# An attention kernel's score banks: two PSUM banks to three, and the row-sum accumulator from PSUM to SBUF

**Profiler page.** How to read it: one execution, slowest core, us unless ns; L and a number is a source line. 1 busy time by engine, 2 the same in 40 slices (tenths; PEclk the granted TensorE clock), 3 DMA queues, 4 the chain that set the end, 5 groups by cost and what they waited for, 6 DMA issues and landing times.

```text
span 3720.8 us, 60161 instructions
## 1 busy us (share of the span) xinstructions
PE 3496.1 (94%) x15304; PEld 2079.9 (56%) x15304; DVE 2235.9 (60%) x3567; ACT 1815.4 (49%) x3073; POOL 2285.8 (61%) x1732
## 2 busy tenths in 40 slices
PE   6999999999999989999899999999999999999974
PEld 5555565556555565555655556555565556555542
DVE  6666366654666556664666646666466665666543
ACT  4444454445545555454554445454455545544531
POOL 2666556664666737777466665776556665666732
PEclk9999999999999999999999999999999999999986
DMA  4000120002222242222422223222232224122278
GB/s 136 11 13 8 45 69 21 20 16 91 83 71 74 69 134 64 70 70 69 128 77 76 76 73 104 77 76 73 93 106 75 76 63 121 50 77 71 66 233 266
DMA packets 215667, 296.93 MB, mean 80 GB/s; under 512 B 79537, under 2 KB 80049, under 8 KB 215473
## 3 DMA queue, kind: packets, MB, share of 16 engines
q1 hardware_dynamic: 215472, 294.70, 26.6%
HBM read 185.60 MB, written 83.89 MB: 72 GB/s over the span
## 4 chain that ended last, share of the span: by engine, by line
PE 79%; DVE 9%; issue 6%; ACT 2%; DMA 2%; POOL 1%; DVEq 0%; ACTq 0%; SPq 0%; POOLq 0%
PE sum_bank L1061 25%; PE max_bank L874 12%; PE score_bank L939 11%; PE score_bank L941 10%; DVE tile_max L712 6%; PE score_bank L904 4%; PE side_bank L904 3%; PE side_bank L992 3%; ACT probs L576 1%; PE side_bank L1007 1%; PE side_bank L952 1%; PE side_bank L892 1%; PE side_bank L954 1%; PE side_bank L1009 1%; DVE cqueries L778 1%
## 5 line engine op out<-in xcount | busy, mean ns | idle before, releaser
L463 POOL TENSOR_TENSOR pool_total<-pool_total,probs 128x512 f32<-128x512 f32 x1408 | 1808.1, 1284 | 737.9 <-ACT probs L576 660.6
L712 DVE TENSOR_REDUCE tile_max<-max_bank 128x1 f32<-128x512 f32 (+1 forms) x1920 | 1295.7, 689 | 869.9 <-PE max_bank L874 837.2
L576 ACT ACTIVATE probs<-score_bank 128x512 f32<-128x512 f32 x2048 | 1203.6, 599 | 1074.1 <-PE score_bank L941 1038.9
L1061 PE MATMUL sum_bank<-probs,values 128*64 128x512 f32 x4096 | 935.4, 598 | 0.0
L939 PE MATMUL score_bank<-queries,keys_high 128*128 (+1 forms) x2048 | 859.8, 420 | 43.7 <-ACT probs L576 30.8
L874 PE MATMUL max_bank<-keys_high,search_q 128*128 128x512 f32 x1792 | 815.7, 456 | 17.2 <-DVE tile_max L712 1.6
L941 PE MATMUL score_bank<-queries_shift,keys_low 128*128 128x512 f32 x2048 | 815.6, 398 | 0.0
L1061 PEld LDWEIGHTS sum_bank<-probs,values 128*64 128x64 f32 x4096 | 271.2, 136 | 531.4 <-issue 473.0
L874 PEld LDWEIGHTS max_bank<-keys_high,search_q 128*128 128x128 f32 x1792 | 338.9, 189 | 359.2 <-DVE tile_max L712 160.0
L939 PEld LDWEIGHTS score_bank<-queries,keys_high 128*128 128x128 f32 x2048 | 390.6, 191 | 225.2 <-ACT probs L576 114.1
L941 PEld LDWEIGHTS score_bank<-queries_shift,keys_low 128*128 128x128 f32 x2048 | 390.3, 191 | 71.7 <-issue 3.3
(11 more groups left out here) (158 smaller groups left out, 3206.6 us busy)
## 6 DMA issues: line engine op xcount, KB each, us to landing
x_in<-in_x SPq DMA_DIRECT2D x64, 1024.0 KB, 5.7
resid<-in_x SPq DMA_DIRECT2D x56, 1024.0 KB, 5.5
out<-resid SPq DMA_DIRECT2D x56, 1024.0 KB, 4.4
search_q<-queries SPq DMA_DIRECT2D x64, 256.0 KB, 3.0
lat_in<-lat_scratch SPq DMA_DIRECT2D x120, 128.0 KB, 3.1
mix_in<-lat_scratch SPq DMA_DIRECT2D x112, 128.0 KB, 3.2
mix_in<-clat_scratch SPq DMA_DIRECT2D x112, 128.0 KB, 3.3
queries_shift<-queries SPq DMA_DIRECT2D x64, 128.0 KB, 4.4
```

Source lines behind the costliest of these rows:

```text
L463: nc.gpsimd.tensor_tensor(pool_total[:, :], pool_total[:, :], probs[:, t % NE, :], ALU.add)\
L576: nc.scalar.activation(probs[:, t % NE, :], score_bank[t % 2][:, :], ACT.Exp).then_inc(probs_ready, 1)
L712: nc.vector.reduce_max(out, searched[:, :], AX.X).then_inc(max_taken, 1)
L1061: mm(sum_bank[half, :], values[:, u, :], probs[:, u % NE, :], start=u < 2, stop=u >= KEYTILES - 2).then_inc(probs_used, 1)
```

**Timings so far.**

- median of 3 executions: 3,722.34 us (3,720.2 to 3,724.22)
- the profiled execution's own time / its span: 3,722.62 us / 3,720.8 us
- mean granted TensorE clock: 0.975 of full speed
- PE matmuls busy: 3,496.1 us, 94%
- VectorE (DVE) busy: 2,235.9 us, 60%
- ScalarE (ACT) busy: 1,815.4 us, 49%
- GpSimd (POOL) busy: 2,285.8 us, 61%
- chain that ended last, by engine: PE 79%, DVE 9%, issue 6%, ACT 2%, DMA 2%, POOL 1%

**Task.**

```python
th = conv1x1(feature_map, w_theta).reshape(B, L, HW)      # B = 8, L = 64, HW = 4096
ph = conv1x1(feature_map, w_phi).reshape(B, L, HW)
g = conv1x1(feature_map, w_g).reshape(B, L, HW)
lat = casual_attention(th, ph, g).reshape(B, L, H, W)     # softmax(q k^T) v
sa_out = gamma_sa * conv1x1(lat, w_o) + feature_map
enc = conv1x1(sa_out, w_theta).reshape(B, L, HW)
lat2 = casual_attention(enc, phi_c, phi_c).reshape(B, L, H, W)   # phi_c: 256 concepts
out = gamma_moca * conv1x1(lat2, w_o) + sa_out
```

**Change tried.** A third score bank takes the PSUM bank that VectorE accumulated its share of the row sums in; that sum now lies in a new SBUF buffer, `dve_total`. Tile t uses bank t % 3, scores run four tiles ahead, and the wait before a score names the tile that last held its bank. The searches and the shift row of the next block are one step earlier. The first searches and the tail's output use the third score bank where they used `total_bank`.

```diff
-LEAD = 3
+LEAD = 4
+NS = 3
-SHIFT_STEP = 27
-SEARCHED = [min(SEARCHES, -(-(t + 1) * SEARCHES // 26)) for t in range(KEYTILES)]
+SHIFT_STEP = 26
+SEARCHED = [min(SEARCHES, -(-(t + 1) * SEARCHES // 25)) for t in range(KEYTILES)]
...
+        dve_total = sb("dve_total", [PART, BLOCK])
...
-        score_bank = [bank(f"score_bank{i}") for i in range(2)]
+        score_bank = [bank(f"score_bank{i}") for i in range(NS)]
-        total_bank = bank("total_bank")
-        first_search_bank = max_bank + [sum_bank, total_bank]
+        first_search_bank = max_bank + [sum_bank, score_bank[2]]
-        tail_out_banks = [score_bank, [sum_bank, total_bank]]
+        tail_out_banks = [score_bank[0:2], [sum_bank, score_bank[2]]]
...
-                nc.scalar.activation(probs[:, t % NE, :], score_bank[t % 2][:, :], ACT.Exp).then_inc(probs_ready, 1)
+                nc.scalar.activation(probs[:, t % NE, :], score_bank[t % NS][:, :], ACT.Exp).then_inc(probs_ready, 1)
...
-                    if t == SHIFT_STEP + LEAD - 1 and not last:
+                    if t == SHIFT_STEP + 2 and not last:
                         copy_shift(b, j + 1, 1 - parity)
...
-                    nc.vector.tensor_tensor(total_bank[:, :], probs[:, DVE_TILES[0] % NE, :],
+                    nc.vector.tensor_tensor(dve_total[:, :], probs[:, DVE_TILES[0] % NE, :],
                                             probs[:, DVE_TILES[1] % NE, :], ALU.add).then_inc(probs_added, 2)
...
-                nc.vector.tensor_tensor(total_bank[:, :], total_bank[:, :], probs[:, t % NE, :], ALU.add)\
+                nc.vector.tensor_tensor(dve_total[:, :], dve_total[:, :], probs[:, t % NE, :], ALU.add)\
...
-                nc.vector.tensor_tensor(total[:, :], total_bank[:, :], pool_total[:, :], ALU.add)\
+                nc.vector.tensor_tensor(total[:, :], dve_total[:, :], pool_total[:, :], ALU.add)\
...
-                mm(score_bank[t % 2][:, :], keys_high[:, t * PART:(t + 1) * PART], queries_flat[:, q_cols(b, j)],
+                mm(score_bank[t % NS][:, :], keys_high[:, t * PART:(t + 1) * PART], queries_flat[:, q_cols(b, j)],
...
                     for t in range(LEAD):
-                        if t >= 2:
-                            pe.wait_ge(probs_ready, kb * KEYTILES + t - 1)
+                        if t >= NS:
+                            pe.wait_ge(probs_ready, kb * KEYTILES + t - NS + 1)
                         score(b, 0, t, 0)
...
-                        pe.wait_ge(probs_ready, n + LEAD - 1)
+                        held = t + LEAD - NS if ahead < KEYTILES else max(
+                            u for u in range(KEYTILES) if u % NS == (ahead - KEYTILES) % NS)
+                        if ahead < KEYTILES + NS:
+                            pe.wait_ge(probs_ready, kb * KEYTILES + held + 1)
+                        else:
+                            pe.wait_ge(probs_ready, (kb + 1) * KEYTILES + ahead - KEYTILES - NS + 1)
```

More of the change, by code:

```diff
@@ L937, in score @@
             def score(b, j, t, parity):
-                mm(score_bank[t % 2][:, :], keys_high[:, t * PART:(t + 1) * PART], queries_flat[:, q_cols(b, j)],
+                mm(score_bank[t % NS][:, :], keys_high[:, t * PART:(t + 1) * PART], queries_flat[:, q_cols(b, j)],
                    start=True, stop=False)
-                mm(score_bank[t % 2][:, :], keys_low[:, t * PART:(t + 1) * PART], queries_shift[:, parity, :],
+                mm(score_bank[t % NS][:, :], keys_low[:, t * PART:(t + 1) * PART], queries_shift[:, parity, :],
                    start=False, stop=True).then_inc(scores_ready, 1)
```

**After the run.** Run time went up by 4.5%.

| | before | after |
|---|---|---|
| median | 3,723.28 us (4 executions) | 3,889.32 us (3,885.64 to 3,900.28, 4 executions) |
| ratio | | 1.0451, 95% interval 1.0428 to 1.0474 |
| profiled execution's own time / its span | 3,722.62 / 3,720.8 us | 3,888.15 / 3,886.3 us |
| mean granted TensorE clock | 0.975 | 0.960 |
| PE / VectorE / ScalarE / GpSimd busy | 3,496.1 / 2,235.9 / 1,815.4 / 2,285.8 us | 3,533.5 / 2,379.1 / 1,775.3 / 2,383.6 us |

What follows compares the result with a forecast made beforehand. The prediction took TensorE as the bound, its matmuls standing at 3,496.1 of 3,720.8 us. Its terms, 80 - 30 - 11 - 4 = 35 us gained, gave 3,688 us, range 3,645 to 3,722 us.

Steps and rivals of the forecast that it cites:

- the price of the denser searches: Packing 32 searches into 25 steps instead of 26: one more double step in 56 blocks, 0.2 us each, 11 us lost.
- a change from PSUM to SBUF leaves an addition as long as it was: VectorE's row-sum additions: 690 ns with one PSUM operand, 1,226 ns for 1,024 columns in SBUF, so nothing gained by moving.
- strongest way to slower: VectorE gives back all 80 us, SBUF additions are held up beside GpSimd: about 3,737 us; chance of any slowdown over 0.2%: 0.11.
- The gain from the third bank: Score and value-sum weight loads wait 172.4 us; some 120 us removed, part hidden behind running matmuls, so about 80 us gained.
- VectorE giving it back: Steps with an addition overfill VectorE, so about 30 of the 80 us return as longer waits for search banks.
- The shift chain: From shift matmul to next block's first score: the copy and two exponentials where one stood, 4 us lost.

**Why the prediction was wrong.**

The prediction was a gain of 35 us, from 3,723 to 3,688 us. The measured outcome is a loss of 166 us, to 3,889.3 us.

**The main cause is where one search falls.** `SEARCHED` with 25 in place of 26 does not only add a double step, it moves the others: they fall in steps 0, 4, 8, 13, 17, 21 before, and in 0, 3, 7, 10, 14, 17, 21 after. The double of step 14 stands behind VectorE's step 13, with an addition and then the two maxima of the concept attention, which take 1.28 us together. With two search banks, the search of step 15 needs the first maximum of step 14. So TensorE stands idle for 1.8 us a block, and in 34 of the 56 blocks its granted clock then drops to 0.50, the 1.2 GHz level, for about 3.4 us, in which the next value sums run slowly. Moving this one search from step 14 to step 13 in the changed kernel brought it from 3,889.3 to 3,732.0 us, 157 of the 166 us, with nothing else altered. Moving one search from step 13 to step 14 in the kernel before, with its two banks and its sum in PSUM, made it 3,873.2 us. The 157 us divide, by the mean granted clock of the two spans, into about 58 us of clock (3,886.3 x 0.040 = 155 us of full speed lost, against 3,735.4 x 0.026 = 97 us; 34 stretches of 3.4 us at half speed come to the same) and about 99 us of standing (56 pauses of some 1.9 us would be 107).

**The step that failed** was the price of the denser searches: "Packing 32 searches into 25 steps instead of 26 makes one more double step in 56 blocks, some 0.2 us each: 11 us". It counted the double steps and gave each a flat price. A double in step 14 costs about 3.0 us a block more than one in step 13, since VectorE takes the maxima in its program's order, behind the two of the concept attention. In place of 11 us this term measured 157. The rows were there: the concept maxima took 1.28 us at a stretch in the profile before, beside the value sums that hid them, and both step lists can be written down from the formula.

**That a change from PSUM to SBUF leaves an addition as long as it was** did not hold either. The prediction took the same time for both, from a subtraction wholly in SBUF that took 1,226 ns for 1,024 columns; 63 of its 64 starts had 0.17 us or less left of a GpSimd operation, and the one with 0.80 us left took 1,880 ns. In the changed kernel the later additions took 1,086 ns in the mean, for 693. From the start and end of all 448: 293 began while a GpSimd operation was under way, and 261 of these ended 546 to 553 ns after that operation did; the other 155 took 686 ns. One such case, in the timeline of the changed kernel:

```profile
199.55 2.97 POOL L464 TENSOR_TENSOR pool_total<-pool_total,probs 128x512 f32<-128x512 f32 x2
...
200.17 1.23 DVE L754 TENSOR_TENSOR dve_total<-dve_total,probs 128x512 f32<-128x512 f32 x1
```

The first of the two GpSimd additions (usually 1,286 ns) ends at about 200.84 us, the VectorE addition at 201.40. GpSimd was held up in turn: 332 of its 1,408 additions took over 1,330 ns, for 8 in the kernel before, nearly all of them begun while VectorE added. With the PSUM accumulator the 384 later additions took 681 to 700 ns, though 212 of them began beside GpSimd; a row maximum of the same tile, with one SBUF input, took 674 to 689 ns. The profile before already held the effect, in the first addition of a block, whose two inputs are both tiles of `probs` in SBUF:

```profile
L749 DVE TENSOR_TENSOR total_bank<-probs x64: 689/690/1249, 101.1 to 3514.1; 128x512 f32<-128x512 f32 x64
```

The 8 of these 64 that began beside GpSimd took 987 to 1,249 ns and ended 556 or 557 ns after its operation. The prediction had this mechanism in its strongest way to slower, as a hold-up beside GpSimd, but that way came to 3,737 us, with a chance of 0.11 for all that is slower. This is what the Trainium skill, SBUF — State Buffer, in "Who interferes with whom" says: a VectorE instruction with two SBUF inputs and a GpSimd instruction that reads SBUF exclude one another, and the second to issue is blocked. By that rule, the traces agree, with two limits: what was left after the release took 548 ns and not the full 686, and in 6 cases, where VectorE began within 21 ns of GpSimd, it was GpSimd that waited. But it was the smaller cause. The accumulator moved to SBUF alone cost nothing (3,724.7 us for 3,725.7): no wait of a TensorE load grew by more than 2 us in sum, so VectorE had room for it. Beside the third bank it costs about 34 us: with the search moved back the kernel takes 1.0017 times the time before, and 0.9926 times when a row maximum also stands in for each addition; with the search left in step 14 the two times are 3,889.3 and 3,855.1 us. That was enough to miss by: with the search moved back the kernel still took 3,732.0 us, above the 3,722 us at the top of the stated range.

**The gain from the third bank** was sized at 80 us and had 30 us taken off for VectorE giving it back. The waits of score loads for the exponential fell as foreseen, from 114.1 to 39.3 us. But the value sums, whose loads waited 58.3 us, waited 79.7 us with the search in place; that they run early behind faster scores and meet ScalarE again is a reading that was not tested. And the waits for search banks rose by 31 us even with short operations on VectorE. The prediction allowed 30 us, but of time and not of waits, so the match is luck. Without the long additions and the misplaced search, the third bank, the lead and the denser searches together gave 27.6 us net.

**The shift chain** was to cost 4 us, with two exponentials between the shift row's copy and the next block's first score. It cost nothing that can be seen: the stretch of steps that holds it is 10.45 us for 10.60, and scores waited for the copy only at the starts of the 8 images, 7.7 us in both kernels.

Put together by the ratios of these runs: the bank, the lead and the denser searches give -0.74%, the long additions +0.91%, the misplaced search +4.3%, which makes the measured +4.5%. The three are steps from one kernel to the next, so they add up by construction.

What stays open: why the clock falls behind some of the 56 pauses and not behind others (34 stretches at half clock; 45 with row maxima in place of the additions), and why the sum in SBUF lengthens the additions more beside three banks (1,160 ns in the mean with the search in place) than beside two (835 ns). The counts show that more of them begin while GpSimd works, 287 against 198 of 448, but what shifts them was not isolated. Nor was it separated whether the 34 us come from the greater length or from VectorE having less room.

**What to carry to other kernels.**

When work is spread over steps by a formula, write out the list of steps for the old and the new parameter and look at what stands beside each item on the engine that must answer, in that engine's own order; a changed divisor is a reschedule. An added operation should be priced at its place: whether the next consumer's buffer comes free before or behind a long neighbour, and whether something hides the wait. A pause of less than 2 us on a nearly saturated TensorE can cost, as here, half as much again by the clock that follows. And an accumulator that gives up its PSUM bank for SBUF can make VectorE and GpSimd hold each other up, so look where both inputs of the operation lie and not only at its size.

**What the runs showed of the hardware.**

- A VectorE addition of 128x512 float32 with both inputs in SBUF, begun during a GpSimd addition, mostly ends about 548 ns after it: 674 ns at least and 1,810 ns at most in one kernel, with no change to the work. With one input in PSUM it takes 680 to 700 ns. GpSimd additions that begin during such a VectorE addition are held up too: their mean went from 1,284 to 1,352 ns.
- TensorE pauses of 1.8 us, which recur once a block, were followed by stretches of half clock: 34 with 56 pauses in the changed kernel, 40 in the kernel before with one search late, 45 in the changed kernel with row maxima in place of the additions. Without the pauses there was none inside the attention steps, the start of an image apart.
